# Keys and values of the whole context at once, keys in three f32r passes, and layer 0's first inputs loaded one stage earlier

## The chip, the cores and the metric

One core of a Trainium2 chip runs the whole program. The metric is the device time of one execution in microseconds (us). TensorE is called PE, ScalarE ACT, VectorE DVE, GpSimd POOL; SyncE (SP) issues nearly all DMAs.

## What is computed

Two cross-attention layers over 16 batch rows of 512 tokens, model width 512, with a context of 77 tokens per row, and between them a Mamba2 block. What matters here:

```python
# layer 0, 16 heads of 32                    # layer 1's cross-attention, 8 heads of 64
q = query @ Wq + bq                          q = ln(h) @ Wq
k = key_in @ Wk + bk                         k = enc @ Wk
v = key_in @ Wv + bv                         v = enc @ Wv
```

`key_in` and `enc` are the same context, `ctx_1024` of shape (16, 77, 512), so the keys and values of both layers are four products of the same 1232 tokens (16 x 77) with four 512 x 512 matrices. Everything is float32.

## The kernel before

The program has four stages, one behind the other, with a barrier of all engines between two: `keys_values`, `layer0`, `mamba`, `layer1`. The first writes keys and values of both layers to scratch in HBM, and the others read them a batch row at a time.

`keys_values` (from line 110) takes the context in 11 blocks of `KV_TILE` = 112 tokens. An order written out by hand runs on each engine. For each block SP loads x (`load`, L227); ACT rounds it to f32r, the high part (L176), DVE subtracts to get the low part (L203), and makes a plain f32 copy for the keys (L218). Values are made in three f32r passes (`mm3`, L92 to L95: high x high, low x high, high x low), x the stationary side and 512 columns of weights the moving one. Keys are plain f32 products (L161): the weights are stationary, 128 x 128, and the 112 tokens of the block move; the trace has two records for each. Bank 0 and 1 of PSUM hold the values of the layers, 2 and 3 the keys, one bank each, and a block's sums must be read out before the next block's go in: DVE reads the values and keys of layer 0 (L209, L213), adding the bias, ACT those of layer 1 (L186, L189). SP stores them (L242, L244, L247). The value weights are split into high and low parts ahead of the first block (L171, L198).

`layer0` starts behind the barrier. SP issues the four chunks of x of batch row 0 and, between them, the four of Wq (L588, L602), then bq, keys, mask, the four chunks of Wo (L606), values, and x of row 1, where each chunk waits for the low part of the same chunk of row 0 (`x_in` is a single buffer). ACT issues three loads of broadcast rows and loads a table (L375), then splits x (L381) and Wq (L414) chunk by chunk; POOL makes the low part of x (L534), DVE that of Wq (L458). Then slots t = 0, 1, ...: PE does a query tile (`query`), scores, weighted sums and projection of different tiles; in slot t ACT splits x chunk t + 4 (row 1 in the first four slots), one chunk of Wo (L425), then adds the bias to the query tile (L430). Raw Wq shares memory with `res`, raw Wo with `y`.

## Time and profile before

| | us |
|---|---|
| median of 3 runs | 3275.01 (3274.25 to 3277.05) |
| the profiled execution | 3272.14 |
| its span in the trace | 3270.3 |
| keys-and-values stage, to layer 0's first DMA issue | 0 to 160.14 |

The profile is of one execution. Its span runs from the first to the last instruction; the execution takes 1.84 us more. A row of a group has the line of the kernel, the engine, the operation, what is written and read, the shapes, how often, busy us and mean ns, and the idle time ahead with what ended it. Matmul ends are modelled and overlap the next start, so the spacing of starts is the cost of one.

### The profile page before, as it was taken

The page shows a single profiled execution, that of the slowest core. Times are in us where ns is not written, and L with a number is a line of the kernel's source. Part 1 is how long each engine was busy: PE and PEld are TensorE (multiplying, and loading weights), DVE is VectorE, ACT ScalarE, POOL GpSimd, SP SyncE. Part 2 cuts the span into 40 slices and gives each one's busy share as a digit, 9 for nine tenths or more (in the row PEclk, how much of TensorE's full clock was granted, in tenths as well). Part 3 has the DMA queues.
Part 4 walks back from the last instruction along what each step waited for, and adds up shares of the span by engine and source line. Part 5 has one row for each costly group of instructions (what it writes and reads, how often), then busy time and mean ns, then how long its engine had stood idle before and what let it go on. Part 6 is the DMA issues. An engine that isn't in the chain of part 4 may idle for free. (4 is left out here: it accounts for less than half of the span.)

```text
span 3270.3 us, 49813 instructions
## 1 busy us (share of the span) xinstructions
PE 3020.0 (92%) x18376; PEld 2265.0 (69%) x18376; DVE 2217.1 (68%) x3553; ACT 1506.9 (46%) x3249; POOL 1725.1 (53%) x1605
## 2 busy tenths in 40 slices
PE   8879999993799999999999999999999779999998
PEld 7735555552677777777777777777777656777775
DVE  2168899882877777777777777777777576666643
ACT  1156777773433333333333333333333267666663
POOL 0036999986466666666576657665765511111110
PEclk9989999996899999999999999999999889999999
DMA  4332333323322322232223222322232354444423
GB/s 127 89 113 85 103 108 102 103 81 124 94 68 88 113 71 82 88 112 71 82 88 111 72 82 88 109 74 82 87 106 77 116 155 147 154 137 137 147 84 100
DMA packets 212273, 331.54 MB, mean 101 GB/s; under 512 B 67504, under 2 KB 100912, under 8 KB 211520
## 3 DMA queue, kind: packets, MB, share of 16 engines
q1 hardware_dynamic: 207008, 327.55, 31.7%
q8 instruction: 147, 2.41, 0.3%
q10 hardware_dynamic: 5024, 0.81, 0.2%
q14 instruction: 94, 0.77, 0.1%
HBM read 249.98 MB, written 78.32 MB: 100 GB/s over the span
## 5 line engine op out<-in xcount | busy, mean ns | idle before, releaser
L93 PE MATMUL mb_ps<-mb_yh,mb_wih 128*128 128x512 f32 (+1 forms) x1216 | 498.8, 410 | 14.7 <-DVE mb_cv L1032 11.1
L94 PE MATMUL mb_ps<-mb_yl,mb_wih 128*128 128x512 f32 (+1 forms) x1216 | 483.2, 397 | 0.0
L95 PE MATMUL mb_ps<-mb_yh,mb_wil 128*128 128x512 f32 (+1 forms) x1216 | 482.8, 397 | 0.0
L1032 DVE SCALAR_TENSOR_TENSOR mb_cv<-mb_ps,mb_cw,mb_cv 128x511 f32<-128x511 f32 (+2 forms) x480 | 356.7, 743 | 99.2 <-ACT mb_cv L905 71.3
L1178 POOL TENSOR_TENSOR mb_xw<-mb_xp,shared 128x192 f32<-128x192 f32 x256 | 214.6, 855 | 344.2 <-DVE shared L1070 295.0
L1608 POOL TENSOR_TENSOR l_sc<-l_sc,l_rs 128x616 f32<-128x616 f32 x64 | 77.9, 1217 | 515.3 <-DVE l_rs L1586 515.3
L1185 POOL TENSOR_TENSOR shared<-shared,mb_g 128x512 f32<-128x512 f32 x256 | 325.3, 1292 | 13.5 <-ACT mb_g L984 13.5
L1170 POOL TENSOR_TENSOR shared<-shared 128x512 f32<-128x512 f32 x128 | 165.9, 1296 | 279.0 <-DVE shared L1041 279.0
L1070 DVE TENSOR_TENSOR_SCAN shared<-shared,mb_eyes 128x512 f32<-128x512 f32 x256 | 300.9, 1212 | 0.3 <-DMA shared<-scratch_decay 0.3
L1191 POOL TENSOR_TENSOR shared<-mb_ct,shared 128x384 f32<-128x384 f32 x256 | 297.2, 1181 | 0.0
L93 PEld LDWEIGHTS mb_ps<-mb_yh,mb_wih 128*128 128x128 f32 (+1 forms) x1216 | 224.6, 185 | 79.2 <-DVE mb_cv L1032 18.1
L95 PEld LDWEIGHTS mb_ps<-mb_yh,mb_wil 128*128 128x128 f32 (+1 forms) x1216 | 224.5, 185 | 62.1
L94 PEld LDWEIGHTS mb_ps<-mb_yl,mb_wih 128*128 128x128 f32 (+1 forms) x1216 | 225.1, 185 | 52.9 <-issue 0.2
L1041 DVE SCALAR_TENSOR_TENSOR shared<-shared,mb_skip,mb_ps 128x512 f32<-128x512 f32 x128 | 95.2, 744 | 219.7 <-PE mb_ps L799 219.7
L93 PE MATMUL l_ps<-l_xh,l_wqh 128*128 128x512 f32 x512 | 218.7, 427 | 21.2 <-DVE l_wql L458 19.7
L919 ACT ACTIVATE mb_ush<-shared 128x512 fp32r<-128x512 f32 x128 | 80.9, 632 | 311.4 <-POOL shared L1170 311.4
L93 PE MATMUL l_ps<-l_woh,l_ch 128*128 128x512 f32 x512 | 206.5, 403 | 10.3 <-DVE l_res L472 4.6
L93 PE MATMUL mb_ps<-mb_woh,mb_ush 128*128 128x512 f32 x512 | 209.2, 409 | 2.7 <-DVE mb_usl L1076 2.7
L95 PE MATMUL l_ps<-l_woh,l_cl 128*128 128x512 f32 x512 | 203.9, 398 | 0.0
L94 PE MATMUL l_ps<-l_wol,l_ch 128*128 128x512 f32 x512 | 203.9, 398 | 0.0
L94 PE MATMUL l_ps<-l_xl,l_wqh 128*128 128x512 f32 x512 | 203.9, 398 | 0.0
L95 PE MATMUL l_ps<-l_xh,l_wql 128*128 128x512 f32 x512 | 203.4, 397 | 0.0
(211 smaller groups left out, 7197.4 us busy)
## 6 DMA issues: line engine op xcount, KB each, us to landing
shared<-scratch_decay SPq DMA_DIRECT2D x128, 512.0 KB, 5.3
shared<-scratch_prefix SPq DMA_DIRECT2D x128, 384.0 KB, 4.1
l_x_in<-in_xT SPq DMA_DIRECT2D x64, 256.0 KB, 2.7
l_xb<-in_x SPq DMA_DIRECT2D x64, 256.0 KB, 3.2
scratch_y<-l_y SPq DMA_DIRECT2D x64, 256.0 KB, 3.5
mb_y<-scratch_y SPq DMA_DIRECT2D x64, 256.0 KB, 4.5
scratch_o<-mb_y SPq DMA_DIRECT2D x64, 256.0 KB, 4.6
l_o_in<-scratch_o SPq DMA_DIRECT2D x64, 256.0 KB, 5.7
```

Source lines behind the costliest of these rows:

```text
L93: e.matmul(out, w[0], x[0], start=start, stop=False)
L94: e.matmul(out, w[0], x[1], start=False, stop=False)
L95: return e.matmul(out, w[1], x[0], start=False, stop=stop)
L919: e.activation(us[0][:, i % 2, :], u[:, i % 2, :], ACT.Copy).then_inc(u_high.sem, 1)
L1032: e.scalar_tensor_tensor(out=cv[:, ring, n:S], in0=ps[:, bank, 0:S - n], scalar=cw[:, j, k:k + 1], in1=cv[:, ring, n:S], op0=ALU.mult, op1 ...
L1041: e.scalar_tensor_tensor(out=u[:, i % 2, :], in0=xs[:, i % 3, :], scalar=skip[:, m:m + 1], in1=ps[:, Y, :], op0=ALU.mult, op1=ALU.add).the ...
L1070: e.tensor_tensor_scan(gm[:, i % GR, j, :], gm[:, i % GR, j, :], eyes[:].rearrange("p c t -> p (c t)"), 0.0, ALU.mult, ALU.add).then_inc(l ...
L1170: e.tensor_tensor(u[:, i % 2, :], u[:, i % 2, :], sz[:, i % 3, :], ALU.mult).then_inc(u_ready.sem, 1)
L1178: e.tensor_tensor(xw[:, :, cols], xp[:, i % 2, 0:TQ - 1, cols], gm[:, i % GR, j, P - 1:LATE:P].unsqueeze(2).broadcast_to([P, TQ - 1, 64]), ...
L1185: e.tensor_tensor(gm[:, i % GR, j, :], gm[:, i % GR, j, :], g[:], ALU.mult).then_inc(gm_ready.sem, 1)
L1191: e.tensor_tensor(cp[:, i % 2, j, :], ct[:, P:S], cp[:, i % 2, j, :], ALU.mult).then_inc(cp_ready.sem, 1)
L1608: e.tensor_tensor(sc[:, i % SR, :, :, :], sc[:, i % SR, :, :, :], rs[:, i % SR, :, :].unsqueeze(3).broadcast_to([P, 2, KT, C]), ALU.mult). ...
```

## The change

All 1232 tokens lie in SBUF. SP loads x in four chunks of 128 features, each with a chunk of layer 0's value weights behind it, then all other weights in chunks. ACT and DVE split each chunk and all four weight matrices. PE first runs, chunk by chunk, over six token tiles of 128 (six PSUM banks), then 12 key groups of layer 0 (4 output tiles x token blocks of 416, 416 and 400, two banks in turn, now also in three f32r passes), then the other 14 value tiles, then 12 key groups of layer 1. ACT reads all keys out, DVE all values, through rings of four buffers, and SP stores them. ACT splits the weights of layer 1 ahead of key groups 3 and 6. After the keys of layer 0 are stored, SP loads row 0 of x and Wq of layer 0 into places that this stage no longer uses; layer 0 finds them there and no longer loads or waits for them. In layer 0 raw Wo now shares memory with `res` and raw Wq with `y`, and the waits of `normalise` and `add_rest` change accordingly. The mentioned parts of the diff, without most declarations of buffers and semaphores and without the removed lines of `keys_values`, which stand above:

```diff
@@ -107,149 +107,188 @@
...
+def keys_values(nc, a, scratch, first_x, first_wq):
...
+        T = a["ctxT"].shape[1]
+        VT = [slice(n, min(n + P, T)) for n in range(0, T, P)]
+        KB = [slice(n, min(n + 416, T)) for n in range(0, T, 416)]
+        NV, NK = len(VT), KT * len(KB)
+        VBANKS, KBANKS, RING = 6, 2, 4
+        KEYS = [(m, n) for m in range(KT) for n in range(len(KB))]
+        names = ("wv0", "wk0", "wv1", "wk1")
+        raw = {n: sb(f"{n}", [P, KT, D]) for n in names}
+        x_in, xs = sb("x_in", [P, KT, T]), [sb(f"x{h}", [P, KT, T], F32R) for h in "hl"]
+        ws = {n: [sb(f"{n}{h}", [P, KT, D], F32R) for h in "hl"] for n in names}
...
+        ks, vs = sb("ks", [P, RING, 416]), sb("vs", [P, RING, D])
...
         @block.tensor
         def tensor_program(e):
...
+            def values(l, i, k):
+                j = l * NV + i
+                tokens = VT[i]
+                w.wait_ge(x_low, k)
+                w.wait_ge(w_low[f"wv{l}"], k)
+                w.wait_ge(v_ready, j - VBANKS)
+                done = mm3(e, ps[0:tokens.stop - tokens.start, j % VBANKS, :], [x_[:, k, tokens] for x_ in xs], [w_[:, k, :] for w_ in ws[f"wv{l}"]], k == 0, k == KT - 1)
+                if k == KT - 1:
+                    done.then_inc(v_summed.sem, 1)
+            def keys(l, i):
+                j = l * NK + i
+                m, n = KEYS[i]
+                tokens = KB[n]
+                for k in range(KT):
+                    w.wait_ge(x_low, k)
+                    w.wait_ge(w_low[f"wk{l}"], k)
+                    w.wait_ge(k_ready, j - KBANKS)
+                    done = mm3(e, ps[:, VBANKS + j % KBANKS, 0:tokens.stop - tokens.start], [w_[:, k, m * P:(m + 1) * P] for w_ in ws[f"wk{l}"]],
+                               [x_[:, k, tokens] for x_ in xs], k == 0, k == KT - 1)
+                done.then_inc(k_summed.sem, 1)
+            for k in range(KT):
+                for i in range(VBANKS):
+                    values(0, i, k)
+            for i in range(NK):
+                keys(0, i)
+            for l, i in [(0, i) for i in range(VBANKS, NV)] + [(1, i) for i in range(NV)]:
+                for k in range(KT):
+                    values(l, i, k)
+            for i in range(NK):
+                keys(1, i)
         @block.scalar
         def scalar_program(e):
...
+            def split_w(n, k):
+                w.wait_ge(w_loaded[n][k])
+                e.activation(ws[n][0][:, k, :], raw[n][:, k, :], ACT.Copy).then_inc(w_high[n].sem, 1)
+            def finish_keys(l, i):
+                j = l * NK + i
+                m, n = KEYS[i]
+                width = KB[n].stop - KB[n].start
+                w.wait_ge(k_summed, j)
+                w.wait_ge(k_stored[j % RING], j // RING - 1)
+                if l:
+                    e.activation(ks[:, j % RING, 0:width], ps[:, VBANKS + j % KBANKS, 0:width], ACT.Copy).then_inc(k_ready.sem, 1)
+                else:
+                    w.wait_ge(bk_loaded)
+                    e.activation(ks[:, j % RING, 0:width], ps[:, VBANKS + j % KBANKS, 0:width], ACT.Identity, bias=bk[:, m:m + 1]).then_inc(k_ready.sem, 1)
+            for k in range(KT):
+                w.wait_ge(x_loaded[k])
+                e.activation(xs[0][:, k, :], x_in[:, k, :], ACT.Copy).then_inc(x_high.sem, 1)
+                split_w("wv0", k)
+            for k in range(KT):
+                split_w("wk0", k)
+            for i in range(NK):
+                if i in (3, 6):
+                    for k in range(KT):
+                        split_w(names[i // 3 + 1], k)
+                finish_keys(0, i)
+            for i in range(NK):
+                finish_keys(1, i)
         @block.vector
         def vector_program(e):
...
+            def split_w(n, k):
+                w.wait_ge(w_high[n], k)
+                e.tensor_tensor(ws[n][1][:, k, :], raw[n][:, k, :], ws[n][0][:, k, :].bitcast(F32), ALU.subtract).then_inc(w_low[n].sem, 1)
+            def finish_values(l, i):
+                j = l * NV + i
+                width = VT[i].stop - VT[i].start
+                w.wait_ge(v_summed, j)
+                w.wait_ge(v_stored[j % RING], j // RING - 1)
+                if l:
+                    e.tensor_copy(vs[0:width, j % RING, :], ps[0:width, j % VBANKS, :]).then_inc(v_ready.sem, 1)
+                else:
+                    w.wait_ge(bv_loaded)
+                    e.tensor_tensor(vs[0:width, j % RING, :], ps[0:width, j % VBANKS, :], bv[0:width, :], ALU.add).then_inc(v_ready.sem, 1)
+            for k in range(KT):
+                w.wait_ge(x_high, k)
+                e.tensor_tensor(xs[1][:, k, :], x_in[:, k, :], xs[0][:, k, :].bitcast(F32), ALU.subtract).then_inc(x_low.sem, 1)
+                split_w("wv0", k)
+            for k in range(KT):
+                split_w("wk0", k)
+            for i in range(VBANKS):
+                finish_values(0, i)
+            for n in ("wv1", "wk1"):
                 for k in range(KT):
+                    split_w(n, k)
+            for l, i in [(0, i) for i in range(VBANKS, NV)] + [(1, i) for i in range(NV)]:
+                finish_values(l, i)
         @block.sync
         def sync_program(e):
...
+            def store_values(l, i):
+                j = l * NV + i
+                w.wait_ge(v_ready, j)
+                e.dma_start(scratch[f"v{l}"][VT[i], :], vs[0:VT[i].stop - VT[i].start, j % RING, :]).then_inc(v_stored[j % RING].sem, 16)
+            def store_keys(l, i):
+                j = l * NK + i
+                m, n = KEYS[i]
+                w.wait_ge(k_ready, j)
+                e.dma_start(scratch[f"k{l}"][m, :, KB[n]], ks[:, j % RING, 0:KB[n].stop - KB[n].start]).then_inc(k_stored[j % RING].sem, 16)
+            for k in range(KT):
+                e.dma_start(x_in[:, k, :], a["ctxT"].rearrange("(k p) t -> p k t", p=P)[:, k, :]).then_inc(x_loaded[k].sem, 16)
+                e.dma_start(raw["wv0"][:, k, :], wide(a["Wv0"])[:, k, :]).then_inc(w_loaded["wv0"][k].sem, 16)
+            for n in names[1:]:
                 for k in range(KT):
+                    e.dma_start(raw[n][:, k, :], wide(a[f"W{n[1:]}"])[:, k, :]).then_inc(w_loaded[n][k].sem, 16)
+                if n == "wk0":
+                    e.dma_start(bk[:], tiles(a["bk0"]), allow_slow_non_contiguous=True).then_inc(bk_loaded.sem, 16)
+                    e.dma_start(bv[:], spread(a["bv0"])).then_inc(bv_loaded.sem, 16)
+            for i in range(VBANKS):
+                store_values(0, i)
+            for i in range(NK):
+                store_keys(0, i)
+            w.wait_ge(w_low["wv0"], KT - 1)
+            w.wait_ge(x_low, KT - 1)
+            for k in range(KT):
+                e.dma_start(first_x[:, k, :], wide(a["xT"][0])[:, k, :]).then_inc(first_loaded.sem, 16)
+                e.dma_start(first_wq[:, k, :], wide(a["Wq0"])[:, k, :]).then_inc(first_loaded.sem, 16)
+            for l, i in [(0, i) for i in range(VBANKS, NV)] + [(1, i) for i in range(NV)]:
+                store_values(l, i)
+            for i in range(NK):
+                store_keys(1, i)
+            w.wait_ge(first_loaded)
+            for n, stored in ((2 * NV, v_stored), (2 * NK, k_stored)):
+                for r in range(RING):
+                    w.wait_ge(stored[r], (n - 1 - r) // RING)
+def layer0(nc, a, scratch, first_x, first_wq, shared, rows):
@@ -261,8 +300,10 @@
...
-        x_in = sb("x_in", [P, KT, S])
+        x_in = first_x
+        sb("x_in", [P, KT, S])
         xs = [sb(f"x{h}", [P, 2, KT, S], F32R) for h in "hl"]
+        y = sb("y", [P, YR, D])
         wq, wo = ([sb(f"{n}{h}", [P, KT, D], F32R) for h in "hl"] for n in ("wq", "wo"))
@@ -277,19 +318,18 @@
...
         res = sb("res", [P, RR, D])
-        y = sb("y", [P, YR, D])
...
-        raw = {"wq": res, "wo": y}
+        raw = {"wq": first_wq, "wo": res}
...
-        wq_loaded, wo_loaded = ([s.dma(f"{n}{k}_loaded") for k in range(KT)] for n in ("wq", "wo"))
+        wo_loaded = [s.dma(f"wo{k}_loaded") for k in range(KT)]
@@ -376,7 +416,7 @@
             def split_x(i):
                 b, k = divmod(i, KT)
-                w.wait_ge(xT_loaded[k], b)
+                w.wait_ge(xT_loaded[k], b - 1)
...
                 e.activation(xs[0][:, b % 2, k, :], x_in[:, k, :], ACT.Copy).then_inc(x_high.sem, 1)
@@ -390,7 +430,7 @@
             def normalise(i):
                 b, q = divmod(i, TQ)
                 w.wait_ge(shift_ready, b)
-                w.wait_ge(wo_low, KT - 1)
+                w.wait_ge(wq_low, KT - 1)
                 w.wait_ge(y_stored[i % YR], i // YR - 1)
@@ -410,7 +450,6 @@
             for k in range(KT):
                 split_x(k)
-                w.wait_ge(wq_loaded[k])
                 e.activation(wq[0][:, k, :], raw["wq"][:, k, :], ACT.Copy, scale=HD0 ** -0.5).then_inc(wq_high.sem, 1)
             for t in range(END):
@@ -452,8 +491,7 @@
         def vector_program(e):
...
-            def split_weight(name, k, whole, loaded, high, low, scale):
-                w.wait_ge(loaded[k])
+            def split_weight(name, k, whole, high, low, scale):
                 w.wait_ge(high, k)
@@ -467,7 +505,7 @@
                 b, q = divmod(i, TQ)
                 w.wait_ge(projected, i)
...
-                w.wait_ge(wq_low, KT - 1)
+                w.wait_ge(wo_low, KT - 1)
                 w.wait_ge(normed, i - RR)
...
                 w.wait_ge(summed, i)
@@ -487,15 +525,15 @@
                 w.wait_ge(c_low, i - 1)
...
+            for k in range(KT):
+                split_weight("wq", k, wq, wq_high, wq_low, HD0 ** -0.5)
             w.wait_ge(bq_loaded)
             e.tensor_scalar(bq[:], bq[:], HD0 ** -0.5, None, ALU.mult).then_inc(bq_scaled.sem, 1)
-            for k in range(KT):
-                split_weight("wq", k, wq, wq_loaded, wq_high, wq_low, HD0 ** -0.5)
             mask_factor(0)
             for t in range(END):
                 if t < KT:
-                    split_weight("wo", t, wo, wo_loaded, wo_high, wo_low, 1.0)
+                    split_weight("wo", t, wo, wo_high, wo_low, 1.0)
                 if 0 <= t - MASK < SLOTS:
                     i = t - MASK
@@ -597,9 +635,6 @@
                 w.wait_ge(weighed, last(b - 2))
                 e.dma_start(v[:, b % 2, :], scratch["v0"][b * C:(b + 1) * C, :]).then_inc(values_loaded[b % 2].sem, 16)
-            for k in range(KT):
-                load_xT(k)
-                e.dma_start(raw["wq"][:, k, :], wide(a["Wq0"])[:, k, :]).then_inc(wq_loaded[k].sem, 16)
             e.dma_start(bq[:], tiles(a["bq0"]), allow_slow_non_contiguous=True).then_inc(bq_loaded.sem, 16)
...
             for k in range(KT):
@@ -1677,10 +1712,12 @@
...
-    keys_values(nc, a, scratch)
+    with ExitStack() as ctx:
+        first_x, _, first_wq = (ctx.enter_context(nc.sbuf_tensor(f"first_{n}", [P, k, S], F32)) for n, k in (("x", KT), ("parts", 4 * KT), ("wq", KT)))
+    keys_values(nc, a, scratch, first_x, first_wq)
     with nc.sbuf_tensor("shared", [P, SHARED], F32) as shared:
...
-    layer0(nc, a, scratch, shared, rows)
+    layer0(nc, a, scratch, first_x, first_wq, shared, rows)
```

## Rows read from the trace of the kernel before

**Rows 1.** The page, part 1: busy us of each engine (share of the span).

```profile
PE 3020.0 (92%) x18376; PEld 2265.0 (69%) x18376; DVE 2217.1 (68%) x3553; ACT 1506.9 (46%) x3249; POOL 1725.1 (53%) x1605
```

**Rows 2.** Order of time, 0 to 70: start us, us, engine, line, out<-in.

```profile
4.48 0.63 ACT L171 ACTIVATE kv_wv0h<-kv_wv 128x512 fp32r<-128x512 f32 x1 [2.47 <-DMA kv_wv<-in_Wv]
...
11.98 0.77 PE L93 MATMUL kv_ps<-kv_wv0h,kv_x_h 128*112 128x512 f32 x1 [11.98 <-DVE kv_x_l L203]
...
12.55 0.63 PE L94 MATMUL kv_ps<-kv_wv0l,kv_x_h 128*112 128x512 f32 x1
...
17.42 0.39 PE L94 MATMUL kv_ps<-kv_wv1l,kv_x_h 128*112 128x512 f32 x1
...
17.65 0.40 PE L95 MATMUL kv_ps<-kv_wv1h,kv_x_l 128*112 128x512 f32 x1
```

**Rows 3.** Order of time, end of the keys-and-values stage.

```profile
154.30 0.54 ACT L189 ACTIVATE kv_k1s<-kv_ps 128x448 f32<-128x448 f32 x1 [6.53 <-PE kv_ps L161]
...
155.29 0.98 SPq L247 DMA_DIRECT2D scratch_v<-kv_v  x2
160.14 0.36 SPq L588 DMA_DIRECT2D l_x_in<-in_xT  x1
```

**Rows 4.** Groups by shape, 0 to 156: xcount | busy us, mean ns | idle.

```profile
L161 PEld LDWEIGHTS kv_ps<-kv_x_f,kv_wk 128*128 128x128 f32 x704 | 80.3, 192 | 1.2
L161 PE MATMUL kv_ps<-kv_x_f,kv_wk 128*128 128x112 f32 x704 | 80.2, 275 | 0.0
...
L94 PE MATMUL kv_ps<-kv_wv1l,kv_x_h 128*112 128x512 f32 x44 | 17.4, 396 | 0.0
...
L209 DVE TENSOR_TENSOR kv_v<-kv_ps,kv_bv 112x512 f32<-112x512 f32 x11 | 7.5, 683 | 3.3 <-DMA scratch_v<-kv_v 3.3
```

**Rows 5.** Order of time, start of layer 0.

```profile
161.53 1.28 ACT L375 ACT_TABLE_LOAD   x1 [6.68 <-issue]
...
164.16 0.63 ACT L381 ACTIVATE l_xh<-l_x_in 128x512 fp32r<-128x512 f32 x1 [1.35 <-DMA l_x_in<-in_xT]
...
164.87 1.26 POOL L534 TENSOR_TENSOR l_xl<-l_x_in,l_xh 128x512 fp32r<-128x512 f32 x1 [4.61 <-ACT l_xh L381]
...
173.26 2.48 DVE L458 SCALAR_TENSOR_TENSOR l_wql<-l_res,l_wqh 128x512 fp32r<-128x512 f32 x4
...
174.00 0.79 PE L93 MATMUL l_ps<-l_xh,l_wqh 128*128 128x512 f32 x1 [19.73 <-DVE l_wql L458]
...
176.72 0.63 ACT L381 ACTIVATE l_xh<-l_x_in 128x512 fp32r<-128x512 f32 x1 [3.69 <-DMA l_x_in<-in_xT]
...
178.27 0.40 PE L95 MATMUL l_ps<-l_xh,l_wql 128*128 128x512 f32 x1
178.77 0.69 ACT L430 ACTIVATE l_qt<-l_ps,l_bq 128x512 f32<-128x512 f32 x1 [0.90 <-PE l_ps L95]
```

**Rows 6.** Windows: us, busy (x) by engine, PEclk, DMA share, GB/s.

```profile
4.00:6.00 2.00, 0.00 (x0) 0.00 (x0) 0.69 (x1) 1.26 (x2) 0.00 (x0) 1.00 1.03 373
...
157.00:160.00 3.00, 0.00 (x0) 0.00 (x0) 0.00 (x0) 0.00 (x0) 0.00 (x0) 0.51 0.36 122
164.00:168.00 4.00, 0.00 (x0) 0.00 (x0) 0.00 (x0) 1.26 (x2) 1.26 (x1) 0.50 1.00 335
300.00:400.00 100.00, 98.41 (x550) 57.54 (x543) 90.34 (x106) 72.47 (x117) 90.45 (x90) 1.00 0.30 99
```

**Rows 7.** Groups by shape, whole span: copy and subtraction of 1024 columns.

```profile
L955 ACT ACTIVATE mb_wih<-shared 128x1024 fp32r<-128x1024 f32 x8 | 8.5, 1137 | 0.0
...
L1089 DVE SCALAR_TENSOR_TENSOR mb_wil<-shared,mb_wih 128x1024 fp32r<-128x1024 f32 x8 | 9.7, 1274 | 0.3 <-ACT mb_wih L955 0.3
```

**Rows 8.** Order of time, 1053 to 1058: f32r matmuls with 16-column weights.

```profile
1053.12 0.40 PE L93 MATMUL mb_ps<-mb_yh,mb_wih 128*16 128x512 f32 x1
...
1053.35 0.39 PE L94 MATMUL mb_ps<-mb_yl,mb_wih 128*16 128x512 f32 x1
```

**Rows 9.** Order of time, 2523 to 2525.5: f32 matmuls of one column.

```profile
2523.96 1.05 PE L852 MATMUL mb_ps<-mb_ones,shared 128*128 128x1 f32 x8
```

More of the change, by code:

```diff
@@ L107, in wide @@
     return matrix.rearrange("(k p) n -> p k n", p=P)
-def keys_values(nc, a, scratch):
+def keys_values(nc, a, scratch, first_x, first_wq):
     with ExitStack() as ctx:
@@ L126, in keys_values @@
         ctx.callback(s.clear)
[L127 to L129 removed]
+        x_loaded = [s.dma(f"x{k}_loaded") for k in range(KT)]
+        w_loaded = {n: [s.dma(f"{n}{k}_loaded") for k in range(KT)] for n in names}
         bk_loaded, bv_loaded = s.dma("bk_loaded"), s.dma("bv_loaded")
[L131 to L137 removed]
+        x_high, x_low = s.one("x_high"), s.one("x_low")
+        w_high, w_low = ({n: s.one(f"{n}_{part}") for n in names} for part in ("high", "low"))
+        v_summed, v_ready, k_summed, k_ready = (s.one(n) for n in ("v_summed", "v_ready", "k_summed", "k_ready"))
+        v_stored, k_stored = ([s.dma(f"{n}{i}_stored") for i in range(RING)] for n in "vk")
+        first_loaded = s.dma("first_loaded", 2 * KT)
         block = ctx.enter_context(nc.Block())
[L140 to L141 removed]
         @block.tensor
@@ L222, in sync_program @@
             w = Waiter(e)
-            def load(b):
-                w.wait_ge(x_copied, b - 1)
-                w.wait_ge(x_low, b - 1)
-                e.dma_start(x_in[:], a["ctxT"].rearrange("(k p) t -> p k t", p=P)[:, :, columns(b)]).then_inc(x_loaded.sem, 16)
-            load(0)
-            for l in range(2):
-                for k in range(KT):
-                    e.dma_start(wv_raw[l][:, k, :], wide(a[f"Wv{l}"])[:, k, :]).then_inc(wv_loaded[l][k].sem, 16)
-            for l in range(2):
-                e.dma_start(wk[l][:], wide(a[f"Wk{l}"])).then_inc(wk_loaded[l].sem, 16)
@@ L235, in sync_program @@
-            e.dma_start(bk[:], tiles(a["bk0"]), allow_slow_non_contiguous=True).then_inc(bk_loaded.sem, 16)
-            e.dma_start(bv[:], spread(a["bv0"])).then_inc(bv_loaded.sem, 16)
-            for t in range(1, rows + 1):
-                if t < rows:
-                    load(t)
-                b = t - 1
-                w.wait_ge(k0_ready, b)
-                e.dma_start(scratch["k0"].rearrange("m p t -> p m t")[:, :, columns(b)], k0s[:]).then_inc(k0_stored.sem, 16)
-                w.wait_ge(k1_ready, b)
-                e.dma_start(scratch["k1"].rearrange("m p t -> p m t")[:, :, columns(b)], k1s[:]).then_inc(k1_stored.sem, 16)
-                for l in range(2):
-                    w.wait_ge(v_ready[l], b)
-                    e.dma_start(scratch[f"v{l}"][columns(b), :], v_s[l][:]).then_inc(v_stored[l].sem, 16)
```

85 lines of the change are left out of this document (removed).

## The prediction

> **What bounds the kernel now.** I read the page first: TensorE (PE) has work 92% of the span [rows 1], so what counts in any stretch is what PE waits for or issues. The change touches only the first stage (keys and values) and the first microseconds of layer 0, so next come the windows, the groups by shape and the order of time over 0 to 180 us. The reader is to see two things. Within the keys-and-values stage PE never stops: its first matmul starts at 11.98 and the last key sums are read out by ScalarE from 154.30 [rows 2, 3]. Of that, the 704 records of the plain f32 key products take 80.2 us, 0.114 us each [rows 4]; the 264 value matmuls in three f32r passes start every 0.23 us (17.42, 17.65) and 0.43 us at the start (11.98, 12.55) [rows 2]. So the length of this stage is PE's count times PE's spacing, plus a start of 12 us and a tail of 5.84 us (154.30 to 160.14) [rows 3]. Then layer 0 starts and PE is empty from 160.14 to 174.00: x and the query weights are still on their way (the first x chunk is split at 164.16, the low parts of the query weights at 173.26) [rows 3, 5]. In the steady part of layer 0 PE is busy 98.4 of 100 us and VectorE and GpSimd 90 each [rows 6]; its pace comes from its own work, so time gained ahead of it should stay gained.
>
> **The change, part by part.**
>
> *Start of the stage.* Now x comes whole by chunk of 128 features: 128 x 1232 x 4 bytes = 0.631 MB, then 0.262 MB of value weights, four times. In the trace 0.49 MB (x block and first weights) were there when ScalarE started at 4.48 [rows 2], and the rate then is 373 GB/s [rows 6]. The first x chunk needs 0.14 MB more: 4.9 us. A copy of 1024 columns takes ScalarE 1.137 us and the subtraction VectorE 1.274 us [rows 7]; scaled to 1232 columns 1.37 and 1.53. So ScalarE: x 4.9 to 6.3, weights (0.63 [rows 2]) to 6.9; VectorE: x low 6.4 to 7.9, weights low to 8.6. PE starts at 8.6 instead of 11.98. Bounds: 8.0 if the copies overlap better, 10.0 if the chunk lands a microsecond late. Each further chunk pair is 0.893 MB, 2.5 us; ScalarE needs 2.0 and VectorE 2.2 for it; PE works 18 matmuls x 0.23 = 4.1 us on it (six token tiles). So PE, not the load, sets the pace from the first chunk on. Everything through the first key weights is 4.6 MB, there at about 17 us, while PE needs those only at about 27.
>
> *Value products.* 10 token tiles x 4 chunks x 3 passes x 2 layers = 240 matmuls instead of 264, still 512 columns: 240 x 0.23 = 55.2 us. At the start the matmuls are slow here too: 13 of them took 17.42 - 11.98 = 5.44 us instead of 2.99 [rows 2], so 2.4 us on top. (The granted clock has no low value there, but the spacing is what 1.2 GHz would give; I take the spacing.)
>
> *Key products.* 4 output tiles x 3 token blocks x 4 chunks x 3 passes x 2 layers = 288 matmuls of 416 columns (a third of them 400) replace 352 plain f32 products of 112 columns, each two records. The trace has no f32r matmul of under 512 columns. From below: in proportion, 0.23 x 416/512 = 0.187. From above: as a 512 one, 0.23. What would hold them up is the weight load. f32r matmuls of the Mamba stage with weights only 16 columns wide also start every 0.23 us (1053.12, 1053.35) [rows 8] although they have less to load, so at 512 columns the moving side sets the pace. And how short can load plus matmul get? Eight f32 records with one column take 1.05 us of which the last is some 0.25 of pipeline: 0.114 each [rows 9], the same as the 112-column key records [rows 4]. That is why the old keys are dear: they pay the weight load, twice per product. It lies under 0.19, though f32r may pay two of them (0.228, the rival below). I take 0.23 less 96 columns at 2.4 GHz (0.04) = 0.19: 288 x 0.19 = 54.7 us instead of 80.2.
>
> The Trainium skill, "TensorE: Matmul & The Clock Gate", section "The mechanism" (packing small matmuls), speaks against this change: a weight load overlaps with matmuls in flight only where the row groups differ, and here they are all the same; by its section on LDWEIGHTS a load of 128 columns is about 107 ns, an estimate of 288 x 0.107 = 31 us more for the keys, which would leave a gain of some 11 us. The trace does not agree at 512 columns: loads for 128 and for 16 columns give the same 0.23 spacing [rows 2, 4, 8].
>
> *Can the other engines follow?* A key group is 12 x 0.19 = 2.3 us of PE, and there are two banks. ScalarE empties one in some 0.6 us. Twice, ahead of group 3 and group 6, it splits four weight chunks first (4 x 0.63 = 2.5 us). Group 3's bank must be free when groups 3 and 4 are summed, 4.6 us after group 2's end; ScalarE gets there in 0.1 + 0.6 + 2.5 + 0.6 = 3.8. Hidden, with 0.8 us to spare; without that cover it costs at most 2 x 2.5 us. VectorE's evictions (0.683 each [rows 4]) stand against 2.76 us of PE for a value tile. SP issues eight more loads in this stage, 0.49 us each (two take 0.98 [rows 3]) = 3.9 us, ahead of the stores of the last value tiles of layer 0; behind them wait the reuse of four ring slots, 11 us of PE: nothing. The copy to f32 (VectorE) goes; it was behind PE anyway and is worth nothing.
>
> *Sum of the stage.* 8.6 + 2.4 + 55.2 + 54.7 = 120.9 for PE's last product (before 154.3). *Tail:* before, after the last eviction SP issued one key store and two value stores (to 156.27) and waited for the last; now only one key store stands behind the last eviction, two issues (0.98) and some landing time less: I take 4.5 instead of 5.84 (bounds 3.5 and 5.84). Layer 0 starts at 125.4 instead of 160.14: 34.7 us earlier.
>
> *Start of layer 0.* x and query weights lie there. ScalarE issues three loads and loads its table, done 2.67 us after the stage's start (161.53 + 1.28 - 160.14); then x split 0.63, weights 0.63 alternately; GpSimd takes 1.26 for each low part of x [rows 5]. First low x at 4.7, query matmuls from 4.8, one chunk per 1.27 us, at the slow spacing three matmuls are as long: query 0 is summed at about 9.9 (before: 178.27 + 0.40 - 160.14 = 18.5). PE idles about 9 us instead of 20, but the clock had already fallen to 0.51 within 157 to 160 [rows 6], so I count no gain from it. But then ScalarE in slot 0 first splits the first chunk of batch row 1, and its eviction of query 0 stands behind that and behind a weight chunk. In the trace that x chunk was there at 176.72, 16.6 after the start [rows 5]. 2.1 MB of x and query weights no longer lie ahead of it; 2.57 MB do (three broadcast rows, keys, mask, output weights, values, itself), at 335 GB/s [rows 6] 7.7 us, plus some 2.3 to the first byte: 10. Then 0.63 + 0.61 + 0.69 gives the first query tile at 11.9 against 178.77 + 0.69 - 160.14 = 19.3: gain 7.4. Bounds: 8.9 if the chunk comes before query 0 is summed, 4.5 if small rows (keys, mask) slow the queue. From slot 1 on the work is the same, shifted.
>
> *Total.* -34.7 - 7.4 = -42.1. The profiled execution took 3272.14: 3230.0. The median is 2.87 us higher: 3233.
>
> **The rivals.**
>
> *A: a floor per f32r matmul.* If an f32r product needs its two weight halves at 0.114 each, 0.228, the keys cost 288 x 0.04 = 11.5 us more: 3244.5. For it: twice 0.114 is just the spacing seen at 512 columns. Against: 16-wide weights give the same spacing [rows 8].
>
> *B: layer 0 doesn't start sooner by as much.* The first x chunk of row 1 lands behind everything else as before (SP waits for GpSimd's low part before it may issue), or the small pieces of keys and mask hold the queue: the gain there is 1 to 3 instead of 7.4: 3239.
>
> *C: slower.* The weight load of 128 columns isn't hidden under a shorter matmul: each of the 288 key matmuls pays the whole 0.19 us that a load lasts (the old keys list 80.3 us of loads beside 80.2 of matmuls [rows 4], and each single load with 0.19). 288 x 0.19 = 54.7 more: 3288. It decides from 0.15 us of exposed load per key matmul on. Against it: the old key records follow each other in 0.114 although each load is listed with 0.19. (The Trainium skill's rule above is this mechanism.)
>
> *D: the change brings more.* Tail 3.5 and the x chunk in time: -2.5: 3230, inside the main case. *E: no effect where it should be:* the load of 4.6 MB ahead of the keys comes late and PE waits in the first chunks, start 8.6 becomes 14: 3238.
>
> **How the numbers follow.** Main case 0.76: 3233, own range 3227 to 3239. A 0.08, B 0.08 and E 0.04, 3238 to 3245; C 0.02; the rest (0.02) in an unknown stall of a few us, same or a little faster. The range goes from 3226 to 3244. A change under 0.2% (6.5 us) can't be told from none with this kernel. Only C ends slower: 0.02; within 0.2% 0.01; faster 0.97.
>
> **What would show it.** In the profile after: first PE matmul at 8 to 10 us; key matmuls 0.19 apart (0.23 shows A, 0.3 or more C); no PE gap in the stage over a microsecond; layer 0's first SP issue at about 125; first query matmul 5 us behind it, its eviction 11 to 12 behind. The prediction is wrong if the steady part of layer 0 does not keep the shift, or if the key spacing is away from 0.19 by more than 0.01.

## The result and the profile after

The changed kernel takes 3230.86 us in the median (four runs, 3225.80 to 3235.04) against 3274.63 for the kernel before beside it: a ratio of 0.9866 (95% interval 0.9849 to 0.9883). The forecast was 3233, range 3226 to 3244. The profiled execution, 3235.04, is the longest of the four; its span is 3233.3, 37.0 shorter than before. Two repeats with other runs of the kernel before gave 0.9875 and 0.9876.

The page of the kernel after, part 1, busy us by engine:

```profile
PE 2990.1 (92%) x17936; PEld 2236.3 (69%) x17936; DVE 2219.1 (69%) x3541; ACT 1510.3 (47%) x3252; POOL 1725.5 (53%) x1605
```

PE's share stays at 92% [rows 1]: the kernel is shorter because PE is busy for 29.9 us less, with 440 matmuls fewer in the records, and waits 7.1 less (37.0 - 29.9).

Groups by shape of the kernel after, 0 to 128 us (xcount | busy us, mean ns | idle before):

```profile
L94 PE MATMUL kv_ps<-kv_xl,kv_wk0h 128*128 128x416 f32 x32 | 11.3, 352 | 0.0
...
L93 PEld LDWEIGHTS kv_ps<-kv_xh,kv_wk0h 128*128 128x128 f32 x48 | 9.0, 188 | 0.1
...
L95 PE MATMUL kv_ps<-kv_xh,kv_wk0l 128*128 128x400 f32 x16 | 5.5, 346 | 0.0
```

The 704 records of the old keys [rows 4] are gone; there are 288 f32r matmuls of 416 or 400 columns, in twelve groups like the first and the last line. A mean of 352 ns is again a modelled end; what one costs is seen in the order of time. Order of time of the kernel after, the keys-and-values stage and the start of layer 0 (start us, us, engine, line, out<-in, [idle before <-releaser]):

```profile
7.98 0.77 PE L93 MATMUL kv_ps<-kv_wv0h,kv_xh 128*128 128x512 f32 x1 [7.98 <-DVE kv_wv0l L220]
...
14.18 0.40 PE L93 MATMUL kv_ps<-kv_wv0h,kv_xh 128*128 128x512 f32 x1
...
27.38 0.35 PE L93 MATMUL kv_ps<-kv_xh,kv_wk0h 128*128 128x416 f32 x1
...
27.56 0.35 PE L94 MATMUL kv_ps<-kv_xl,kv_wk0h 128*128 128x416 f32 x1
...
28.51 0.35 PE L93 MATMUL kv_ps<-kv_xh,kv_wk0h 128*128 128x416 f32 x1
...
120.28 0.50 ACT L195 ACTIVATE kv_ks<-kv_ps 128x400 f32<-128x400 f32 x1 [1.68 <-PE kv_ps L95]
124.30 0.38 SPq L638 DMA_DIRECT2D l_bq<-in_bq  x1
...
127.98 6.34 POOL L572 TENSOR_TENSOR l_xl<-first_x,l_xh 128x512 fp32r<-128x512 f32 x4 [3.56 <-ACT l_xh L421]
128.46 6.42 DVE L496 SCALAR_TENSOR_TENSOR l_wql<-first_wq,l_wqh 128x512 fp32r<-128x512 f32 x4 [34.40 <-ACT l_wqh L453]
...
129.86 0.80 PE L93 MATMUL l_ps<-l_xh,l_wqh 128*128 128x512 f32 x1 [9.62 <-DVE l_wql L496]
...
130.11 12.39 SPq L626 DMA_DIRECT2D first_x<-in_xT  x6
...
135.51 0.40 PE L95 MATMUL l_ps<-l_xh,l_wql 128*128 128x512 f32 x1
138.50 0.63 ACT L421 ACTIVATE l_xh<-first_x 128x512 fp32r<-128x512 f32 x1 [6.95 <-DMA first_x<-in_xT]
...
139.55 0.67 ACT L469 ACTIVATE l_qt<-l_ps,l_bq 128x512 f32<-128x512 f32 x1
```

What to see, from the top: PE starts at 7.98 (11.98 in [rows 2]). The first fifteen matmuls take 6.20 us (7.98 to 14.18); from then on they start every 0.23 us. Six key matmuls take 28.51 - 27.38 = 1.13, 0.188 each. Of all PE groups of the stage only the first has idle time ahead of it, the 7.98 of the start; the others list 0.0. The last key sums are read at 120.28 (154.30 in [rows 3]) and layer 0 starts at 124.30 (160.14). So the stage gives 35.84 us.

Then comes what I had not foreseen. Layer 0's first query tile is written at 139.55 + 0.67 = 140.22, 15.9 behind the start. Before it was 19.3 behind [rows 5]; the forecast was 11.9. Two things stand in the rows. The four low parts of x on POOL take 6.34 and the four of Wq on DVE 6.42, 1.6 each, where POOL alone had 1.26 and DVE alone 0.62 [rows 5]; so query 0 is summed 11.6 behind (135.91). (1.6 is the mean of the four. The first two take 1.27 and 1.35, the other three on either engine 1.7, so a pair costs nearly the sum of the lone times, 1.26 + 0.62.) And ACT waits until 138.50, 14.2 behind, for the first x chunk of batch row 1, which it splits before it may read out the query.

The kernel before already has such a pair, in slot 0, in which DVE's piece takes twice its lone time:

```profile
177.43 1.29 POOL L534 TENSOR_TENSOR l_xl<-l_x_in,l_xh 128x512 fp32r<-128x512 f32 x1 [4.11 <-ACT l_xh L381]
...
177.98 1.29 DVE L458 SCALAR_TENSOR_TENSOR l_wol<-l_y,l_woh 128x512 fp32r<-128x512 f32 x1 [1.89 <-ACT l_woh L425]
```

So slot 0 stands 35.8 + 3.4 = 39.2 ahead of before. Of that some is lost a little later. VectorE's masked products (one per slot) of the kernel after:

```profile
184.85 2.29 DVE L542 TENSOR_TENSOR l_pt<-l_ps,l_mf 77x2048 f32<-77x2048 f32 x1 [2.04 <-PE l_ps L365]
195.31 2.29 DVE L542 TENSOR_TENSOR l_pt<-l_ps,l_mf 77x2048 f32<-77x2048 f32 x1 [3.90 <-PE l_ps L365]
205.28 2.29 DVE L542 TENSOR_TENSOR l_pt<-l_ps,l_mf 77x2048 f32<-77x2048 f32 x1 [1.27 <-PE l_ps L365]
```

The same slots (5, 6, 7) of the kernel before:

```profile
225.20 2.29 DVE L504 TENSOR_TENSOR l_pt<-l_ps,l_mf 77x2048 f32<-77x2048 f32 x1 [3.52 <-PE l_ps L325]
232.74 2.29 DVE L504 TENSOR_TENSOR l_pt<-l_ps,l_mf 77x2048 f32<-77x2048 f32 x1 [2.07 <-PE l_ps L325]
241.56 2.27 DVE L504 TENSOR_TENSOR l_pt<-l_ps,l_mf 77x2048 f32<-77x2048 f32 x1
```

The differences are 40.4, 37.4 and 36.3: four us go in two slots, and from slot 8 to the last slot of the layer the lead stays at 36. The windows of the kernel after (us, busy by engine PE, PEld, DVE, ACT, POOL, then granted clock, DMA share, GB/s) say where:

```profile
171.00:191.00 20.00, 14.62 (x90) 7.62 (x92) 15.72 (x15) 11.05 (x14) 6.89 (x6) 1.00 0.33 102
191.00:198.00 7.00, 7.00 (x31) 2.89 (x23) 3.10 (x3) 3.65 (x4) 4.04 (x3) 0.52 0.06 12
...
300.00:400.00 100.00, 98.41 (x545) 58.18 (x546) 91.56 (x107) 73.47 (x117) 90.61 (x90) 1.00 0.31 99
```

PE is busy all of 191 to 198 at half the clock (0.52, that is 1.2 GHz), behind 20 us in which it had work only 73% of the time. The kernel before has such stretches too, at another place against its slots (201 to 212 and 222 to 229 at 0.53 and 0.52). In the steady part nothing changed [rows 6].

Other runs below bear this reading out. From slot 4 to slot 9 the lead falls from 38.9 to 36.1 in the first profile, by 2.8 us. The first repeat loses 2.8 too, with a stretch at 0.52 from 187 to 194; so does the kernel with Wo early and DVE's low parts (184 to 191 at 0.53). The second repeat has such a stretch only from 192 to 195 (0.50) and loses 1.2. The kernel without the early loads and the one with nothing but them have no second stretch, and their lead rises by 0.4. Two traces do not fit, both with Wo loaded early: 3 us of it (178 to 181 at 0.51 in one, 187 to 190 at 0.50 in the other) and no loss.

### The profile page after: what moved, and what is told of

It is laid out like the page before. It is cut to its first block and busy times, and to the rows that moved or that the text cites. A ratio compares the mean times of both kernels' runs of the same rounds, so it can differ in the third digit from the quotient of the medians.

```text
span 3233.3 us, 48869 instructions
## 1 busy us (share of the span) xinstructions
PE 2990.1 (92%) x17936; PEld 2236.3 (69%) x17936; DVE 2219.1 (69%) x3541; ACT 1510.3 (47%) x3252; POOL 1725.5 (53%) x1605
## 5 line engine op out<-in xcount | busy, mean ns | idle before, releaser
L93 PE MATMUL mb_ps<-mb_yh,mb_wih 128*128 128x512 f32 (+1 forms) x1216 | 498.6, 410 | 14.7 <-DVE mb_cv L1067 11.1
L93 PE MATMUL l_ps<-l_xh,l_wqh 128*128 128x512 f32 x512 | 218.5, 427 | 11.9 <-DVE l_wql L496 10.3
L93 PE MATMUL l_ps<-l_woh,l_ch 128*128 128x512 f32 x512 | 206.2, 403 | 10.3 <-DVE l_res L510 5.8
L95 PE MATMUL mb_ps<-mb_woh,mb_usl 128*128 128x512 f32 x512 | 203.2, 397 | 0.0
```

The lines of the kernel that those rows point to most:

```text
L93: e.matmul(out, w[0], x[0], start=start, stop=False)
L95: return e.matmul(out, w[1], x[0], start=False, stop=stop)
```

## The experiments

In what follows "behind" is the time from the start of layer 0 (the issue of bq, or of x where layer 0 loads it) and "lead" is how much earlier than in the kernel before a slot's masked product starts. All medians are of four runs, or ten where said.

### One part at a time

**Without the early loads.** Everything else as after.

```diff
-            for k in range(KT):
-                e.dma_start(first_x[:, k, :], ...)     # and first_wq, in keys_values
...
+            for k in range(KT):                        # in layer0
+                load_xT(k)
+                e.dma_start(raw["wq"][:, k, :], wide(a["Wq0"])[:, k, :])
```

> The changed kernel with the early loads undone: layer 0 loads row 0 of x and Wq itself, as before. Theory (the gain of the stage and the gain of the early loads are separate terms): the stage ends as in the changed kernel, layer 0's first issue at 124 us, its first query tile 19.3 us behind it instead of 15.9; 3231 + 3.4 = 3234. Rival 1 (the prediction's size of the term, 7.4): 3238. Rival 2 (the start of layer 0 gives the gain back in slots 5 to 8, where the trace of the changed kernel falls from 39.2 to 36.1 us ahead): no difference, 3231.

Measured: 3236.98, ratio 0.9895 (0.988 to 0.991). Order of time:

```profile
123.94 0.33 SPq L621 DMA_DIRECT2D first_x<-in_xT  x1
...
140.54 0.63 ACT L415 ACTIVATE l_xh<-first_x 128x512 fp32r<-128x512 f32 x1 [3.77 <-DMA first_x<-in_xT]
...
141.60 0.67 ACT L464 ACTIVATE l_qt<-l_ps,l_bq 128x512 f32<-128x512 f32 x1
```

The stage alone brings 36.2 (160.14 to 123.94), and the first query tile is 18.3 behind, almost as before. By the ratios (0.9895 against 0.9866 to 0.9876) all but 6 to 9 us of the gain is the stage's; the intervals overlap, so the size is loose. The leads give less: 35.9 in the last slot of layer 0, against 36.3, 39.5 and 38.2 in the three profiles of the kernel after, so 0.4 to 3.6 us. Behind slot 4 those three lose 2.8, 2.8 and 1.2, beside the second stretch at 1.2 GHz, and this kernel, which has none, loses nothing.

**The early loads alone**, in the kernel before (there behind the last use of its x buffer).

```diff
+            w.wait_ge(x_copied, 0)
+            for k in range(KT):
+                e.dma_start(first_x[:, k, :], ...)     # and first_wq
```

> The kernel before with only the early loads of row 0 of x and Wq (into space of their own), and the swap of places in layer 0. Theory: first query tile 15.9 us behind layer 0's start instead of 19.3, 3271. Rival 1 (prediction): 7.4 us, 3267. Rival 2 (given back by slot 9): 3274 to 3275.

Measured: 3266.83 (ten runs), ratio 0.9988 (0.9979 to 0.9997); 5.1 us by the medians. Order of time:

```profile
160.24 0.40 SPq L605 DMA_DIRECT2D l_bq<-in_bq  x1
...
163.80 6.33 POOL L539 TENSOR_TENSOR l_xl<-first_x,l_xh 128x512 fp32r<-128x512 f32 x4 [3.43 <-ACT l_xh L388]
...
171.67 0.63 ACT L388 ACTIVATE l_xh<-first_x 128x512 fp32r<-128x512 f32 x1 [4.32 <-DMA first_x<-in_xT]
...
172.73 0.67 ACT L436 ACTIVATE l_qt<-l_ps,l_bq 128x512 f32<-128x512 f32 x1
```

The x chunk is there 11.4 behind, the tile is written 13.2 behind: 6.1 better than before. The lead is 6.0 in slot 0 and 6.5 in the last slot of the layer, so here it is kept. POOL's low parts again take 1.6 each. The effect has the sign of the forecast and a part of its 7.4: 6.1 by the tile, 5.1 by the medians, 3.9 by the ratio.

**Wide key products without f32r.** As the first kernel of this part (no early loads), keys plain f32 with the new blocks of 416 columns.

```diff
-                    done = mm3(e, ps[...], [w_[:, k, m * P:(m + 1) * P] for w_ in ws[f"wk{l}"]],
-                               [x_[:, k, tokens] for x_ in xs], k == 0, k == KT - 1)
+                    done = e.matmul(ps[...], raw[f"wk{l}"][:, k, m * P:(m + 1) * P], x_in[:, k, tokens], start=(k == 0), stop=(k == KT - 1))
```

> As no_early_loads, but the keys are plain f32 products (96 of 416 or 400 columns instead of 288 f32r ones). Theory: wide plain products are no longer held by the weight load but by the moving side, four times 416 columns at 2.4 GHz and a little, 0.72 us each: 69 us for the keys instead of 54, so 15 us slower than no_early_loads. Rival: the old price of 0.228 us per 112 columns holds per column: 0.85 each, 81 us, 27 us slower, that is all of the gain on the keys is from f32r and none from the width.

Measured: 3247.48, ratio 0.9932 (0.9915 to 0.9948), 10.5 above the kernel that differs from it only in this. Groups by shape:

```profile
L165 PE MATMUL kv_ps<-kv_x_in,kv_wk 128*128 128x416 f32 x128 | 46.0, 512 | 0.0
L165 PE MATMUL kv_ps<-kv_x_in,kv_wk 128*128 128x400 f32 x64 | 22.8, 499 | 0.0
```

68.8 us for the keys, against 80.2 at 112 columns [rows 4] and 53.7 with three passes (192 x 0.188 + 96 x 0.183). Layer 0 starts at 137.39, 13.4 later. So the wider blocks alone would give 11.4 us, and the three passes 13.4 (by the start of layer 0) to 15.1 (by the groups) on top, of which the medians show 10.5.

**Three passes without wide blocks.** The kernel before, keys in three f32r passes of 112 columns. A single x buffer then makes ACT's split of the next block wait for the key sums.

```diff
-                            last = e.matmul(ps[...], wk[l][:, k, m * P:(m + 1) * P], x_f[:, k, :], ...)
+                            last = mm3(e, ps[...], [w_[:, k, m * P:(m + 1) * P] for w_ in wk[l]], [x_[:, k, :] for x_ in x_s], k == 0, k == KT - 1)
...
-                w.wait_ge(v_summed[1], b - 1)          # ACT, ahead of its split
+                w.wait_ge(k_summed[1], b - 1)
```

> The kernel before with only the keys changed: three f32r passes at the old 112 columns (1056 matmuls instead of 352 plain products). Theory: each pays a weight load that is not hidden under 112 columns, 0.114 us: 120 us instead of 80.2, 40 us slower than before. Rival 1: the moving side sets the pace at any width, 112 columns and the same small overhead as at 512, 0.062 us: 65 us, 15 us faster. Rival 2: an f32r matmul costs 0.2 us or more when narrow: 211 us, 130 us slower.

Measured: 3354.39, ratio 1.0245 (1.023 to 1.0261), 81 us slower. Order of time on PE:

```profile
28.79 0.28 PE L94 MATMUL kv_ps<-kv_x_l,kv_wk1h 128*128 128x112 f32 x1
...
29.91 0.27 PE L95 MATMUL kv_ps<-kv_x_h,kv_wk1l 128*128 128x112 f32 x1
...
52.34 0.46 PE L93 MATMUL kv_ps<-kv_wv0h,kv_x_h 128*112 128x512 f32 x1 [2.08 <-DVE kv_v L218]
```

An f32r matmul of 112 columns costs 0.112 (28.79 to 29.91 in ten), what a record of the plain f32 product costs. There are 1056 instead of 704, so 118 us instead of 80: 38 of the 81 us. The rest is this kernel's own. PE stands still some 2.1 us ahead of each block, 20.8 us in all by its groups, and behind each of these breaks value matmuls start every 0.43 us instead of 0.23 (the granted clock of 40 to 240 is 0.88):

```profile
L93 PE MATMUL kv_ps<-kv_wv0h,kv_x_h 128*112 128x512 f32 x44 | 25.8, 587 | 32.9 <-DVE kv_v L218 20.8 <-DVE kv_x_l L208 12.1
```

That group has 19.0 us in the kernel before, and the six groups of value matmuls together 128.9 against 107.6: 21.3 more. 38 + 20.8 + 21.3 = 80, which is by how much its layer 0 is late.

Is it the weight load that both stand on at 112 columns, and not a fixed time of each matmul? The kernel before has plain f32 records with weights of only 64 columns and 128 moving ones, in the Mamba stage:

```profile
1333.59 0.39 PE L796 MATMUL mb_ps<-shared,mb_xp 128*64 128x128 f32 x4
1333.81 0.39 PE L799 MATMUL mb_ps<-shared,mb_hs 128*64 128x128 f32 x4
```

Four take 0.22, so 0.055 each, half of 0.112 at half the weight columns. That excludes a fixed 0.112 for each record and fits the load. It is not proof of it, since these records fill the two halves of the output rows in turn and may overlap for that.

**Narrower blocks, still three passes.** As after, 256 and 208 columns.

```diff
-        KB = [slice(n, min(n + 416, T)) for n in range(0, T, 416)]
+        KB = [slice(n, min(n + 256, T)) for n in range(0, T, 256)]
```

> The changed kernel with token blocks of 256 (and one of 208) for the keys: 480 key matmuls instead of 288. Theory (a matmul costs the greater of its columns at 2.4 GHz plus 0.015 us and of a weight load, 0.114): 0.122 each, 58.6 us instead of 54, and the two banks no longer cover ScalarE's four weight splits ahead of groups 3 and 6 (two groups are 2.9 us, ScalarE needs 3.8): 1 us of PE twice. Together 6 to 7 us slower than the changed kernel. Rival 1 (proportional to columns, no overhead): the keys cost the same, 2 us slower. Rival 2 (load and matmul add up): 0.114 + 0.107 = 0.221 each, 52 us slower.

Measured: 3233.23, ratio 0.9892 (0.9875 to 0.9908); after beside it 3229.02. Order of time:

```profile
28.22 0.28 PE L93 MATMUL kv_ps<-kv_xh,kv_wk0h 128*128 128x256 f32 x1
...
28.57 0.28 PE L93 MATMUL kv_ps<-kv_xh,kv_wk0h 128*128 128x256 f32 x1
```

Three take 0.35, 0.118 each, while their weight loads are listed with 0.19 each and follow each other just as fast. Of those with 208 columns ten take 1.11 (32.58 to 33.69), 0.111 each. Layer 0 starts at 126.38, 3.3 behind the repeat beside it (123.10) and 2.1 and 2.3 behind the other two profiles of the kernel after; the medians are 4.2 apart, for an expected 6 to 7. The bank cover, which this kernel halves, costs little by its waits (us in total, times, longest):

```profile
PEld kv_ps L93 <- ACT kv_ks L198: 0.8, 2, 0.4
```

Together these give the price of one f32r matmul with 128 weight columns at 2.4 GHz: 0.112 at 112 columns, 0.111 at 208, 0.118 at 256, 0.188 at 416, 0.23 at 512. From 256 on it is the time of the columns plus 0.011 to 0.017, and below that 0.11.

### The first microseconds of layer 0

**The kernel after again**, to see how much of the start varies.

> The changed kernel once more, unchanged, to see which part of layer 0's start repeats. In its first profile the first chunk of row 1's x landed 14.2 us behind layer 0's start (predicted 10), in early_loads_only 11.4. Theory (landing under a full queue varies by some us from run to run): 10 to 14 again, first query tile 1.5 us behind it, total 3226 to 3235. Rival (the changed kernel's place for it makes it late each time): 14.2 again, within 0.3.

Measured: 3233.24, ratio 0.9875 (0.9858 to 0.9891). Order of time:

```profile
124.10 0.39 SPq L638 DMA_DIRECT2D l_bq<-in_bq  x1
...
128.94 10.29 SPq L626 DMA_DIRECT2D first_x<-in_xT  x6
...
135.21 0.63 ACT L421 ACTIVATE l_xh<-first_x 128x512 fp32r<-128x512 f32 x1 [4.00 <-DMA first_x<-in_xT]
136.32 0.69 ACT L469 ACTIVATE l_qt<-l_ps,l_bq 128x512 f32<-128x512 f32 x1
```

The stage repeats to 0.2 us. The x chunk is there 11.1 behind (14.2 in the first profile) and the tile 12.9 (15.9). So the same program gets this chunk at different times, and 3.0 of the 4.0 us that the first profile's tile was late (15.9 for 11.9) come and go with it. One microsecond of it is the issue (4.8 behind, 5.8 in the first profile), the rest the transfer: until the chunk is used the DMA moves 264 GB/s here and 229 there. Why the rate differs stays open.

**Wo loaded early as well**, into place that the first stage doesn't use: 1.05 MB less ahead of the chunk. POOL's low parts of row 1's x now also wait for DVE's low parts of Wo.

```diff
+            for k in range(KT):
+                e.dma_start(first_wo[:, k, :], wide(a["Wo0"])[:, k, :]).then_inc(first_loaded.sem, 16)
...
-            for k in range(KT):                        # in layer0
-                e.dma_start(raw["wo"][:, k, :], wide(a["Wo0"])[:, k, :])
...
+                if b == 1:                             # POOL's low parts of row 1's x
+                    w.wait_ge(wo_low, k)
```

> The changed kernel with the four chunks of Wo of layer 0 loaded in the first stage too (1 MB less ahead of row 1's x). Theory (that x chunk is what slot 0 waits for, through ScalarE's order): it lands 3 us earlier, 1.05 MB at 335 GB/s, first query tile at 11.5 to 13 us instead of 15.9, total 3 us less than the changed kernel beside it. Rival 1 (slots 5 to 8 give it back): the first tile is earlier, the total within 1 us. Rival 2 (the landing does not depend on the bytes ahead): no difference in either.

Measured: 3229.44, ratio 0.9862 (0.9848 to 0.9877). Chunk 10.2 behind, tile 12.4. Now the tile (read out at 135.99) waits the last 0.32 us for PE's sum, not for the chunk. POOL's and DVE's low parts still take 6.34 and 6.41, so the bytes of Wo were not what slowed them. The lead is 43.5 in slot 0 and 45.0 in the last slot of the layer, 5.5 more than in after beside it (39.5); the medians show 3.8 (3233.24), with intervals of the ratios that overlap.

**Wo early, and DVE makes the low parts of row 0's x too**, so that POOL stands still meanwhile.

```diff
+                w.wait_ge(x_high, k)                   # DVE
+                e.tensor_tensor(xs[1][:, 0, k, :], x_in[:, k, :], xs[0][:, 0, k, :].bitcast(F32), ALU.subtract)
...
-            for k in range(KT):                        # POOL
-                split_x(k)
+            w.wait_ge(x_low, KT - 1)
```

> As all_three, but without the third edit: Wo loaded early and VectorE making the low parts of row 0's x, ScalarE in its old order. Theory (the old order was right: in all_three slot 0's masked product waits for VectorE's low part of Wo, which waits for ScalarE, which now waits for query tile 1): layer 0 is as far ahead as in wo_early or 1 to 2 us more, 45 to 47 us ahead of before at its 10th slot, total 1 to 6 us below the changed kernel. Rival (VectorE as maker of the low parts is what hurt all_three): 36 us ahead, as there.

Measured: 3226.76, ratio 0.987 (0.9855 to 0.9885); after beside it 3229.02. Order of time:

```profile
124.00 0.38 SPq L641 DMA_DIRECT2D l_bq<-in_bq  x1
...
127.43 0.69 DVE L530 TENSOR_TENSOR l_xl<-first_x,l_xh 128x512 fp32r<-128x512 f32 x1 [33.67 <-ACT l_xh L422]
...
131.65 0.69 DVE L496 SCALAR_TENSOR_TENSOR l_wql<-first_wq,l_wqh 128x512 fp32r<-128x512 f32 x1
...
132.66 0.63 ACT L422 ACTIVATE l_xh<-first_x 128x512 fp32r<-128x512 f32 x1 [1.62 <-DMA first_x<-in_xT]
...
133.15 0.39 PE L95 MATMUL l_ps<-l_xh,l_wql 128*128 128x512 f32 x1
...
133.72 0.67 ACT L469 ACTIVATE l_qt<-l_ps,l_bq 128x512 f32<-128x512 f32 x1
```

DVE alone does the eight low parts in 4.9 us (127.43 to 131.65 + 0.69), where both together took 6.9 (127.98 to 128.46 + 6.42). Query 0 is summed 9.5 behind, the chunk is there at 8.7 and the tile at 10.4. This shows both causes: the bytes ahead of the chunk, and the two engines at once. Of the 5.3 us that the tile gains on after beside it (15.7) the trace keeps all: the lead is 45.4 in slot 0 and 43.9 in the last slot of the layer, against 40.6 and 38.2. (45 to 47 in the tenth slot was expected; it is 43.9.) In the medians only 2.3 show, within what these measurements can't tell apart. It has the lowest median of all kernels here; that it beats the kernel after is not shown.

**ACT reads the query tile first**, ahead of its splits, in slots 0 to 3.

```diff
-                if KT + t < SLOTS:
+                if KT <= t and KT + t < SLOTS:
...
+                if t < KT:                             # behind the query's readout
+                    split_x(KT + t)
+                    w.wait_ge(wo_loaded[t])
+                    e.activation(wo[0][:, t, :], raw["wo"][:, t, :], ACT.Copy, scale=1.0)
```

> The changed kernel with only ScalarE's order changed in slots 0 to 3 (query tile read out ahead of the splits of row 1's x and of Wo). Theory: the first query tile comes at 12.5 us instead of 14 to 16, but the second masked product is late (VectorE's chain, as in all_three), so layer 0 at its 10th slot is behind the changed kernel by 1 to 5 us. Rival: reading out first helps, 1 to 3 us ahead of the changed kernel at the 10th slot.

Measured: 3240.82, ratio 0.991 (0.9895 to 0.9924), 11.8 slower than after beside it. The first tile is written 12.2 behind instead of 15.7, and still the lead falls from 36.2 in slot 0 to 29.6 in slot 2. Waits from the start of layer 0 to 170, in this kernel:

```profile
DVE l_wol L497 <- ACT l_woh L470: 21.5, 4, 7.5
ACT l_qt L466 <- PE l_ps L95: 14.0, 4, 4.4
```

and in after beside it:

```profile
DVE l_wol L496 <- ACT l_woh L464: 12.9, 4, 4.3
```

ACT now waits 14.0 us in four turns for query sums, with the split of Wo behind it. DVE's masked product stands behind that low part, and PE behind the masked product. The splits that looked like an obstacle filled ACT's waits. In the tenth slot this kernel is 9.8 behind after beside it, for an expected 1 to 5: the direction was right, the price too low.

**All three together** (Wo early, DVE's low parts, query first).

> The changed kernel with Wo loaded early, with VectorE making the low parts of row 0's x (GpSimd did; in the trace the two engines took 1.6 us each for what takes 0.62 and 1.26 alone), and with ScalarE reading out the query tile of slots 0 to 3 before it splits row 1's x and Wo. Theory: query 0 is summed at 10 us instead of 11.6 and read out at once: first query tile at 10.8 instead of 15.9, total 4 to 5 us below the changed kernel, 3226. Rival (given back in slots 5 to 8): first tile at 10.8, total within 1 us of the changed kernel.

Measured: 3235.91, ratio 0.9883 (0.9869 to 0.9898). The tile is written 10.3 behind, as early as in the run without the third part, but the lead falls from 41.0 in slot 0 to 35.6 in slot 2, where the run without the third part has 45.4 and 46.7. The third part takes back what the others give.

**The kernel after a third time**, beside the three last ones.

> The changed kernel a third time, beside the two others on this chip. First x chunk of row 1 between 11 and 14 us behind layer 0's start; 36 to 40 us ahead of before at the 10th slot; total 3226 to 3236.

Measured: 3229.02, ratio 0.9876 (0.9862 to 0.9891). The stage ends at 123.10, 1.0 to 1.2 earlier than in the other two, the chunk is there 14.0 behind, the tile 15.7. In the repeats the lead is 42.5 and 40.6 in slot 0 and 39.5 and 38.2 in the last slot of the layer (39.2 and 36.3 in the first profile). Over the whole span, though, it is 38.3 and 44.2 (37.0): behind layer 0, in stages that the change doesn't touch, 6.0 us are won in one profile and 1.2 lost in the other.

## Why the forecast was right, and where it was not

- **Start of the stage**: forecast 8.6, measured 7.98, at the lower bound of 8.0. Slow start of PE: 2.4 forecast; 6.20 - 15 x 0.23 = 2.75 measured.
- **Key products**: forecast 0.19 each, measured 0.188 at 416 and 0.183 at 400 columns, 53.7 us for 54.7. This is the step that carried the forecast. Rival A, a floor of 0.228 per f32r matmul, falls with the first key group, and narrow f32r matmuls at 0.112 do not pay twice the 0.114 of a plain f32 record.
- **Rival C**, the exposed weight load, falls: 0.188 between starts while each load is listed with 0.188 too. The rule of the Trainium skill ("TensorE: Matmul & The Clock Gate", section "The mechanism"), that a weight load overlaps with matmuls in flight only where the row groups differ, does not hold here, neither at 416 nor at 256 columns. (The same section also lets a load into the background weight buffer be pulled ahead, and with that the trace agrees.) What the runs show is a load that costs nothing beside a matmul of 256 columns or more; where the matmul is shorter, 0.11 stays as the floor.
- **The other engines**: no idle row of PE, so the 0.8 us of cover held. With blocks of 256 the waits come to 0.8 in two turns.
- **Tail**: 124.30 - 120.28 = 4.02 for 4.5. The stage in all: 35.84 for 34.7.
- **Start of layer 0, the step that missed**: the term of 7.4 was 3.4 in the first profile, 6.4 and 3.6 in the repeats. Its first part, the first low x at 4.7 and the query matmuls from then on, gave query 0 at 9.9; it was 11.6, because I took POOL's 1.26 and DVE's 0.62 from rows in which they ran alone, although the same trace has the pair at 177.43 and 177.98. Its second part put the x chunk at 10.0, from 2.57 MB at 335 GB/s and 2.3 to the first byte; it was 11.1 to 14.2. SP issues it only 4.8 to 5.8 behind, and from the start of layer 0 until it is used the DMA moves 229 to 264 GB/s in the mean, 2.9 to 3.3 MB where 2.57 were counted, so loads issued behind it must have shared the engines with it. The stated bounds of 4.5 to 8.9 hold one of the three. Rival B (a gain of 1 to 3 and 3239) comes close in its size, but its mechanism is not what set the time: it put the delay on small pieces or on SP's wait for the low part. In the first profile SP issues the chunk at 130.11, 0.9 after the first low part is there (127.98 + 1.27); in the first repeat it waits for it, but only 0.5. With Wo out of the way the chunk came at 10.2 and 8.7, and there SP does issue it right behind the low part.
- **"From slot 1 on the work is the same, shifted"**: nearly. Some 3 us go by slot 8 with a stretch at 1.2 GHz whose place against the slots differs. From slot 0 to the end of the layer the repeats lose 2.9 and 2.4 (the first profile 2.9). From slot 8 on the shift stands. That this stretch is the cause is read from rows, in which the loss goes with its length in all traces but two; no run changes it alone.
- **The total**: 42.1 forecast. The leads at the end of layer 0 are 36.3, 39.5 and 38.2; the medians say 43.8, 40.0 and 42.7. So 7.5, 0.5 and 4.5 us of the medians, some 4 in the mean, are not traced to a row: single executions of either kernel differ by this much in later stages, and the traces give one execution of each. The total came out right with a start of layer 0 that was 1 to 4 us too good, some 3 us that go again by slot 8, and this unexplained part on the other side. That these cancel is luck; the 35 us of the stage are not.

## What to carry to other kernels

Price a stream of weight load and matmul by the larger of a floor (0.112 here, with 128 weight columns) and the columns' time: products of few columns should be made wider before their type is changed, since three f32r passes lose 38 us against plain f32 at 112 columns and gain 15 at 416. When work moves together that was apart, take the durations of the pair, not those of each engine alone. Before an engine's queue is reordered for one early result, look at what the old order put into its waits: reading the query first won 3.5 us for the first tile and lost 12 in the end.
